# Windowed attention and a routed expert layer on one core: send indices on VectorE, integer return rows, weight splits inside the attention steps

### What does this kernel compute?

```python
x = layernorm(x + attention(x))          # 16 heads of 8, keys within 16 tokens; x is (4, 512, 128)
xt = x.reshape(2048, 128)
gate_logits = xt @ Wg + bg               # 8 experts
top_v, top_i = top_k(gate_logits, 2)
expert_label = one_hot(top_i, 8).sum(axis=1)
seq = cumsum(expert_label, axis=0) * expert_label
valid = (seq > 0) & (seq <= 320)         # capacity of an expert
flat_idx = where(valid, arange(8) * 320 + seq - 1, 8 * 320)
disp = zeros(8 * 320 + 1, 128).at[flat_idx].set(xt)[:-1].reshape(8, 320, 128)
h = silu(disp @ W1) * (disp @ W2)        # (128, 512) each per expert
out = h @ W3
y = (softmax(top_v)[:, :, None] * out[top_i, slot of the token]).sum(axis=1)   # 0 beyond the capacity
x = layernorm(x + y)
```

### What does the change do?

- The two chosen experts of a token come from `max_index` on VectorE instead of comparisons and reductions. `base` starts at 320 e - 1, so the count of `RK` plus `base` is at once the row; VectorE writes it as an integer, compares it with the last row of its expert, and copies it by predicate over a table that holds the rows for tokens beyond the capacity. GpSimd makes no indices any more.
- The return rows are stored as integer bits in the rows that are scattered, so the scatter back takes its indices from `xe` itself, and `ret` and its two conversions per expert are gone. The load of expert e from 4 on waits for the scatters back of expert e - 4.
- ScalarE makes one high part in each of the steps 6 to 29, GpSimd one of its twelve low parts in each of the steps 19 to 30; VectorE's twelve stay behind the steps.
- Tiles 6 to 9 are routed as two groups of two. GpSimd sends one tile per step up to step 35 and all that is ready from step 36 on (before: two per step from step 32, then 0, 2, 4, 0, all).
- The low part of the exponentials in the last unit goes from VectorE to GpSimd, and ScalarE takes the exponential of the logit gap one step earlier.

```diff
-GROUPS = [(0, 2), (2, 4), (6, 4), (10, 2), (12, 2), (14, 2)]
+GROUPS = [(0, 2), (2, 4), (6, 2), (8, 2), (10, 2), (12, 2), (14, 2)]
-SENDS_LAST = [0, 2, 4, 0, 2 * NT]
-
-LOW_P_GP = [n for n in range(SPU * (NU - 1)) if n % SPU != 3]
+SENDS = {s: 1 for s in range(SPU * (NU + 1))}
+
+LOW_P_GP = [n for n in range(SPU * NU) if n % SPU != 3 or n >= SPU * (NU - 1)]
-SPLIT_ACT = 8
+SPLIT_FROM = 6
...
+    f[:, P + SM_IOTA:P + SM_IOTA + E] = np.arange(E)
+    f[:, P + SM_BASE:P + SM_BASE + E] = CAP * np.arange(E) - 1
...
+        f[:, P + SM_DUMP + k * NT:P + SM_DUMP + (k + 1) * NT] = (E * CAP + k * T + token).astype(np.int32).view(np.float32)
...
+    d[:, D + 1] = (2 * T + np.arange(E * CAP)).astype(np.int32).view(np.float32)
...
-                    sp.wait_ge(ret_done, 2 * (e - 3))
+                    sp.wait_ge(returned[e % 2], 48 * ((e - 4) // 2 + 1))
...
-            def prepare_indices(i):
-
-                n = GROUPS[i][1]
-                f = flat[:, :, 0:n]
-                gp.wait_ge(label_done, i + 1)
-                link(gp.tensor_scalar(f, pos[:, :, 0:n], -float(CAP), float(E * CAP), ALU.mult, ALU.add))
-                link(gp.tensor_tensor(f, f, table(SM_FLAT, i), ALU.subtract))
-
-            def send_indices(i):
-
-                first, n = GROUPS[i]
-                f, v, sl, ix = flat[:, :, 0:n], valid[:, :, 0:n], slot[:, :, 0:n], index[:, :, first:first + n]
-                gp.wait_ge(slot_done, i + 1)
-                gp.tensor_tensor(f, f, sl, ALU.add).then_inc(gp_chain, 1)
-                steps[0] += 1
-                link(gp.tensor_scalar(v, sl, float(CAP), 1.0, ALU.is_le, ALU.mult))
-                link(gp.tensor_tensor(f, f, v, ALU.mult))
-                link(gp.tensor_tensor(f, f, table(SM_DUMP, i), ALU.add))
-                gp.tensor_copy(ix, f).then_inc(index_done, 1)
+            def await_group(i):
+
                 gp.wait_ge(index_done, i + 1)
                 gp.wait_ge(rows_done, i + 1)
                 gp.wait_ge(x2b_done, i + 1)
...
-                for what, i in after_step(s - 2):
-                    if what == "LG":
-                        prepare_indices(i)
+                if SPLIT_FROM + SPLIT_VE < s <= SPLIT_FROM + 3 * E:
+                    w_split_third(s - SPLIT_FROM - 1)
...
-                now = 1 if s < SPU * NU else 2 if s < SPU * (NU + 1) else SENDS_LAST[min(s - SPU * (NU + 1), 4)]
-                for rows_of in to_send[:now]:
-                    send(*rows_of)
+                now = SENDS.get(s, 2 * NT)
+                for i, t, k in to_send[:now]:
+                    if t == 0 and k == 0:
+                        await_group(i)
+                    send(i, t, k)
                 to_send = to_send[now:]
-
-            for n in range(SPLIT_VE, 3 * E):
-                w_split_third(n)
...
-                gp.wait_ge(ret_done, 2 * (e + 1))
...
-                        back, bass.IndirectOffsetOnAxis(ap=ret[0:n, e % 4, j:j + 1], axis=0),
+                        back, bass.IndirectOffsetOnAxis(ap=xe[0:n, e % 4, j, D + 1:D + 2].bitcast(I32), axis=0),
...
-                for what, i in after_step(s - 2):
+                for what, i in after_step(s - 1):
                     if what == "LG":
                         act.wait_ge(gap_done, i + 1)
...
-            for n in range(SPLIT_ACT, 3 * E):
-                w_high(n)
...
-                link(ve.tensor_tensor(w, g.unsqueeze(1).to_broadcast(both),
-                                      top[:, 0:n, 0:2].rearrange("p t k -> p k t").unsqueeze(3).to_broadcast(both), ALU.is_equal))
-                link(ve.tensor_tensor(w, w, rev.unsqueeze(1).to_broadcast(both), ALU.mult))
-                for k in range(2):
-                    link(ve.tensor_reduce(pos[:, k, 0:n], w[:, k], AX, ALU.max))
-                    link(ve.tensor_tensor(pick[:, k, 0:n], pos[:, k, 0:n].unsqueeze(2).to_broadcast([P, n, E]),
-                                          rev.to_broadcast([P, n, E]), ALU.is_equal))
-                    if k == 0:
-
-                        link(ve.scalar_tensor_tensor(out=w[:, 1], in0=pick[:, 0, 0:n], scalar=-2.0 * E, in1=w[:, 1],
-                                                     op0=ALU.mult, op1=ALU.add))
+                link_all([ve.max_index(which[:, t, :], top[:, t, :], lg[:, t, :]) for t in range(n)])
+                chosen = which[:, 0:n, 0:2].rearrange("p t k -> p k t")
+                link(ve.tensor_tensor(pick[:, :, 0:n], chosen.unsqueeze(3).to_broadcast([P, 2, n, E]),
+                                      small[:, SM_IOTA:SM_IOTA + E].unsqueeze(1).unsqueeze(1).to_broadcast([P, 2, n, E]),
+                                      ALU.is_equal))
                 ve.tensor_tensor(label[:, 0:n], pick[:, 0, 0:n], pick[:, 1, 0:n], ALU.add).then_inc(label_done, 1)
+                link(ve.tensor_scalar(last[:, :, 0:n], chosen, float(CAP), float(CAP - 1), ALU.mult, ALU.add))
...
+                with nc.allow_low_precision("integers below 2**24"):
+                    ve.tensor_reduce(row[:, :, 0:n], w, AX, ALU.add).then_inc(row_done, 1)
+                ve.wait_ge(row_done, i + 1)
+                link(ve.tensor_tensor(fits[:, :, 0:n], row[:, :, 0:n], last[:, :, 0:n], ALU.is_le))
+                for k in range(2):
+                    ins = ve.copy_predicated(index[:, k, first:first + n], fits[:, k, 0:n], row[:, k, 0:n])
+                ins.then_inc(index_done, 1)
...
-                if e >= 4:
-                    ve.wait_ge(returned[e % 2], 48 * ((e - 4) // 2 + 1))
-                ve.wait_ge(xe_in[e % 4], 32 * (e // 4 + 1))
-                ve.tensor_copy(ret[:, e % 4, 0:2], xe[:, e % 4, 0:2, D + 1]).then_inc(ret_done, 1)
-                ve.tensor_copy(ret[0:64, e % 4, 2:3], xe[0:64, e % 4, 2, D + 1:D + 2]).then_inc(ret_done, 1)
...
 def split_in(s):
 
-    n = s // SPU
-    return n if s % SPU == SPU - 1 and n < SPLIT_ACT else None
+    n = s - SPLIT_FROM
+    return n if 0 <= n < 3 * E else None
```

More of the change, by code:

```diff
@@ L28 @@
 I32 = mybir.dt.int32
+U32 = mybir.dt.uint32
 P = 128
@@ L54 @@
 STEPS = SPU * (NU + 3)
-SENDS_LAST = [0, 2, 4, 0, 2 * NT]
-LOW_P_GP = [n for n in range(SPU * (NU - 1)) if n % SPU != 3]
+SENDS = {s: 1 for s in range(SPU * (NU + 1))}
+LOW_P_GP = [n for n in range(SPU * NU) if n % SPU != 3 or n >= SPU * (NU - 1)]
 HEADS = [{"ve": [0], "act": [2], "gp": [1, 3]}, {"ve": [0], "act": [1, 2], "gp": [3]}]
-SPLIT_ACT = 8
+SPLIT_FROM = 6
 SPLIT_VE = 12
-SM_ROW, SM_REV, SM_TOK, SM_DUMP, SM_FLAT, SM = 0, 4, 12, 28, 60, 92
+SM_ROW, SM_IOTA, SM_BASE, SM_TOK, SM_DUMP, SM = 0, 4, 12, 20, 36, 68
 LAG = 3
@@ L103, in constants @@
     f[:, P + SM_ROW:P + SM_ROW + HG] = (p[:, None] % 32) // HD == np.arange(HG)
-    f[:, P + SM_REV:P + SM_REV + E] = E - np.arange(E)
+    f[:, P + SM_IOTA:P + SM_IOTA + E] = np.arange(E)
+    f[:, P + SM_BASE:P + SM_BASE + E] = CAP * np.arange(E) - 1
     token = p[:, None] + P * np.arange(NT)
@@ L107, in constants @@
     for k in range(2):
-        f[:, P + SM_DUMP + k * NT:P + SM_DUMP + (k + 1) * NT] = E * CAP + k * T + token
-        f[:, P + SM_FLAT + k * NT:P + SM_FLAT + (k + 1) * NT] = E * CAP + k * T + token + 1
+        f[:, P + SM_DUMP + k * NT:P + SM_DUMP + (k + 1) * NT] = (E * CAP + k * T + token).astype(np.int32).view(np.float32)
     c["c_f32"] = f
     d = np.zeros((E * CAP, ROW), np.float32)
-    d[:, D + 1] = 2 * T + np.arange(E * CAP)
+    d[:, D + 1] = (2 * T + np.arange(E * CAP)).astype(np.int32).view(np.float32)
     c["c_disp"] = d
@@ L150, in layer_kernel @@
         ident, small = f32c[:, 0:P], f32c[:, P:P + SM]
+        base = small[:, SM_BASE:SM_BASE + E]
+        index = small[:, SM_DUMP:SM_DUMP + 2 * NT].rearrange("p (k t) -> p k t", k=2).bitcast(I32)
         stats = sb("stats", [P, 4, 6], F32)
@@ L196, in layer_kernel @@
         top = sb("top", [P, TR, E], F32, actx)
-        pos = sb("pos", [P, 2, TR], F32, actx)
+        which = sb("which", [P, TR, E], U32, actx)
         label = sb("label", [P, TR, E], BF16, actx)
         seq = sb("seq", [P, TR, E], F32, actx)
[L200 to L203, removed]
+        row = sb("row", [P, 2, TR], I32, actx)
+        last = sb("last", [P, 2, TR], F32, actx)
+        fits = sb("fits", [P, 2, TR], U32, actx)
         gap = sb("gap", [P, TR], F32, actx)
@@ L206, in layer_kernel @@
         wgt = sb("wgt", [P, 2, TR], F32, actx)
-        index = sb("index", [P, 2, NT], I32, actx)
         zero = sb("zero", [P, D], F32, actx)
@@ L221, in layer_kernel @@
         ye = sb("ye", [P, 2, 3, D], F32, ectx)
-        ret = sb("ret", [P, 4, 3], I32, ectx)
         y01 = sb("y01", [P, B, 2, TR, D], F32, ectx)
@@ L280, in layer_kernel @@
         gap_done, egap_done, label_done = map(sem, ("gap_done", "egap_done", "label_done"))
-        slot_done, index_done, rows_done, return_rows = map(sem, ("slot_done", "index_done", "rows_done", "return_rows"))
+        row_done, index_done, rows_done, return_rows = map(sem, ("row_done", "index_done", "rows_done", "return_rows"))
         sent = [sem(f"sent{i}") for i in range(len(GROUPS))]
```

(70 more changed lines are left out.)

### Where does the old version spend its time?

The page is one execution under the profiler, slowest core; times in us unless marked ns, Lnnn a source line. Parts: engine busy times, 40 slices in busy tenths (PEclk is TensorE's granted clock), DMA queues, the critical chain, the costliest instruction groups (busy, mean ns, idle before and its releaser), DMA issues.

```text
span 284.3 us, 5090 instructions
## 1 busy us (share of the span) xinstructions
PE 176.8 (62%) x1680; PEld 137.4 (48%) x1680; DVE 203.4 (72%) x649; ACT 127.6 (45%) x261; POOL 150.9 (53%) x203
## 2 busy tenths in 40 slices
PE   1348969779795796979665522003399999991000
PEld 1024637457563574757454411003299999980000
DVE  1336498998999989998989864843966777771382
ACT  3225665836465363746333201930146666550034
POOL 8036343633274752578345676889901453347382
PEclk9999577955559575555955555555569999996555
DMA  6368499857002590001000010113001111001744
GB/s 178 123 194 222 149 271 335 259 144 247 0 25 80 132 306 21 3 9 30 11 30 20 19 53 25 39 36 95 0 1 29 52 56 55 24 23 42 213 108 126
DMA packets 30249, 26.90 MB, mean 95 GB/s; under 512 B 2704, under 2 KB 26512, under 8 KB 30096
## 3 DMA queue, kind: packets, MB, share of 16 engines
q1 hardware_dynamic: 26160, 22.09, 26.5%
q0 software_dynamic: 1792, 3.44, 3.7%
q10 hardware_dynamic: 2272, 1.05, 1.3%
HBM read 16.84 MB, written 11.06 MB: 98 GB/s over the span
## 4 chain that ended last, share of the span: by engine, by line
DVE 32%; issue 21%; POOL 18%; PE 10%; DMA 8%; ACT 4%; SPq 3%; ACTq 1%; POOLq 0%; DVEq 0%
POOL returned L548 8%; POOL dispatched L500 7%; DVE oc L755 5%; DVE nmax L836 3%; DVE ret L900 3%; DVE vx_lo L729 2%; SPq L363 2%; DVE qx L736 2%; DMA y<-returned 2%; DVE x2a L877 2%; DVE qk_lo L722 1%; DMA qk_bias<-w_proj 1%; PE s_bank L969 1%; PE s_bank L975 1%; PE t_bank L995 1%
## 5 line engine op out<-in xcount | busy, mean ns | idle before, releaser
L320 POOL TENSOR_TENSOR p_lo<-p,p_hi 128x512 f16<-128x512 f32 x21 | 24.3, 1160 | 30.8 <-ACT p_hi L622 26.5
L548 POOL DMA_INDIRECT returned<-ye,ret x24 | 22.6, 940 | 34.1 <-DVE ye L909 28.9
L621 ACT ACTIVATE p<-t_bank 128x512 f32<-128x512 f32 x32 | 19.0, 592 | 38.3 <-PE t_bank L995 38.2
L755 DVE TENSOR_TENSOR oc<-o_bank,rden 32x64 f32<-32x64 f32 x128 | 28.0, 219 | 1.6
L990 PE MATMUL t_bank<-mT,aux 96*128 96x128 bf16 x128 | 18.2, 291 | 14.3 <-DVE mT L833 14.3
L836 DVE TENSOR_REDUCE nmax<-s_bank 128x8 f32<-128x512 f32 x32 | 21.8, 685 | 5.5 <-PE s_bank L975 5.0
L665 ACT ACTIVATE gate<-s_bank 128x320 f32<-128x320 f32 x32 | 14.0, 437 | 23.2 <-PE t_bank L1129 23.2
L919 DVE TENSOR_TENSOR h<-gate,t_bank 128x320 f32<-128x320 f32 x32 | 15.4, 483 | 12.6 <-ACT gate L665 12.6
L465 POOL TENSOR_SCALAR qx<-q,f32c 96x512 f16<-96x512 f16 x24 | 16.8, 707 | 12.7 <-DMA q<-qk_parts 12.5
L969 PE MATMUL s_bank<-half 32*128 32x512 bf16 x32 | 16.8, 525 | 9.7 <-DMA k<-qk_parts 7.6
L1012 PE MATMUL o_bank<-vx_hi,p_hi 128*128 128x66 f16 x128 | 21.5, 232 | 1.4 <-DVE p_lo L320 1.1
(11 more groups left out here) (153 smaller groups left out, 607.8 us busy)
## 6 DMA issues: line engine op xcount, KB each, us to landing
w_raw<-W SPq DMA_DIRECT2D x24, 256.0 KB, 5.3
qk_parts<-qk_hi SPq DMA_DIRECT2D x8, 256.0 KB, 2.2
returned<-zero SPq DMA_DIRECT2D x1, 2048.0 KB, 13.8
y<-returned SPq DMA_DIRECT2D x8, 256.0 KB, 4.5
q<-qk_parts SPq DMA_DIRECT2D x12, 128.0 KB, 2.8
k<-qk_parts SPq DMA_DIRECT2D x12, 128.0 KB, 2.9
dispatched<-c_disp SPq DMA_DIRECT2D x1, 1300.0 KB, 7.7
xe<-dispatched SPq DMA_DIRECT2D x8, 130.0 KB, 2.2
```

The costliest lines, as they stand in the source:

```text
L320: engine.tensor_tensor(p_lo[:, n % 2, :], p32[:, n % 2, :], p_hi[:, n % 2, :], ALU.subtract).then_inc(p_lo_done[n % 2], 1)
L548: gp.indirect_dma_start(back, bass.IndirectOffsetOnAxis(ap=ret[0:n, e % 4, j:j + 1], axis=0), ye[0:n, e % 2, j, :], None).then_inc(returne ...
L755: ins = ve.tensor_tensor(oc[lanes, u % 2, first:second + 1:second - first], num, rden[lanes, n % 2].unsqueeze(3).to_broadcast([QB, 2, NG, ...
```

### How fast was the old version?

| | us |
|---|---|
| median of 3 runs (lowest, highest) | 288.57 (287.61, 288.64) |
| the profiled execution | 286.11 |
| its span | 284.3 |
| busy: VectorE (DVE) | 203.4 |
| busy: TensorE (PE) | 176.8 |
| busy: GpSimd (POOL) | 150.9 |
| busy: ScalarE (ACT) | 127.6 |

### What happened to the run time?

The edit cost 4.5% of the run time.

| | before | changed |
|---|---|---|
| median, us (lowest, highest) | 288.09 (287.54, 288.64) | 301.47 (300.0, 304.56) |
| ratio to before, 95% interval | 1 | 1.0447 (1.0398 to 1.0497) |
| the profiled execution, its span, us | 286.11, 284.3 | 301.64, 299.8 |
| busy in the span: VectorE, TensorE, GpSimd, ScalarE, us | 203.4, 176.8, 150.9, 127.6 | 209.5, 191.4, 142.4, 127.5 |

The change makes the kernel 4.5% slower. The two traces are best cut at events that both have: VectorE's transposes of the heads (`at`, one per unit, eight in all), TensorE's first transposes of an expert's rows, and GpSimd's last scatter back.

A forecast was written before the change was run, and what follows sets the result against it. It took GpSimd to bound the kernel from about 150 us to the first expert. Gains 3.5 + 4.6 + 1.5 less 1 and 3 gave 5.6, rounded to 6 us: 282.5 us, 8 in 10 between 276 and 289.

The forecast's parts named there:

- what GpSimd's moved splits cost: In attention: twelve low parts on GpSimd, 1.2 us each, mostly fit in gaps; 3 us charged for VectorE operations held up.
- the strongest way to the other side: In attention: each of twelve splits holds VectorE its whole 1.2 us, 14 us instead of 3, time about 293 us.
- the 8.86 us copy: VectorE's integer copy of the first return rows, beside GpSimd's weight splits; TensorE idles 4.63 us behind it, 4.6 counted as gain.
- ScalarE's high parts: In attention: sixteen more high parts, 8.41 us on ScalarE, busy 28.5 of 60 us, so most moved work fits in gaps.
- The stall at the first experts: TensorE's idle time behind VectorE's integer copy of the first return rows; its removal was to save 4.6 us.
- The tail: Last scatters before the experts: 3.5 us and 1.5 us gained from index operations removed, 1 us lost on VectorE's end.
- the last group's index operations: Seven GpSimd operations ahead of the last four scatters: 4.2 us removed, some 0.7 us back on VectorE, 3.5 in the sum.
- the earlier groups against the four later scatters: Earlier groups' index operations, about 3 us each, go; four more scatters at step 36 cost about 5 us; net gain 1.5.
- 1 us lost on VectorE: A 1 us loss on VectorE's end, set against the gains from index operations removed from GpSimd.

### Why was the prediction wrong?

It forecast 282.5 us, faster; measured were 301.47 us, slower than 288.09 by a ratio of 1.0447 (1.0398 to 1.0497). The main cause is that GpSimd's weight splits, put into the attention steps, hold VectorE's operations whose operands are all in SBUF. With the splits alone put back behind the steps the stretch between the first and the eighth transpose of the heads fell from 128.8 to 117.4 us, and the kernel took 293.94 us, 7.5 us less; the rest went in a first transpose 1.7 us later and 2.6 us more behind the eighth.

- **The step that failed most: what GpSimd's moved splits cost.** The forecast argued that GpSimd was busy only 32 of 60 us in attention, that most of the moved work fits in gaps, and charged 3 us for VectorE operations held up. Measured, it is 11.4 us for twelve splits, close to the 14 us that the forecast gave as the strongest way to the other side. GpSimd's gaps were there; but what counts is whether VectorE, which had few gaps (busy 54.7 of 60 us), can work beside a split. The trace of before held the answer: the 8.86 us copy next to GpSimd's splits was priced as a gain of the removal, while only 3 us were charged where the splits went.
- **ScalarE's high parts fit, but their data had to be there.** The forecast put all 8.4 us of ScalarE's moved work into gaps. With the GpSimd splits put back and ScalarE's high parts left in the steps, the stretch between the transposes took 117.4 us against 115.8 before, so that is right to 1.6 us. What the forecast left out is when the parts land: step 8 asks for the third one at 42 us, behind fills of 1.3 and 2 MB in the same queue, and ScalarE stood 7.7 us. The first transpose came 5.6 us late; with the fills behind the seventh part the kernel took 297.64 us, 3.8 us less.
- **The stall at the first experts went, and another wait took its place.** The forecast counted 4.6 us for TensorE's idle time behind the integer copy. That is gone, but the forecast passed over the diff's other half: since the scatters back now read their indices from the row buffers, these are free only when the scatters have landed. With four buffers that is too late for TensorE, twice, 4.1 us in all, and the granted clock fell behind both waits; so the stretch of the experts, 66.5 us before, took 68.0 us (66.1 and 66.2 us in two other kernels with four buffers) and gained nothing. With eight buffers the kernel took 295.77 us, 5.7 us less, and the stretch 59.9 us.
- **The tail was right.** The forecast took 3.5 us for the last group's index operations, 1.5 us for the earlier groups against the four later scatters, and 1 us lost on VectorE, 4 us together; from the eighth transpose to the first expert's rows it went from 31.4 to 26.2 us, and to 27.7 to 27.9 us in three other kernels with the same code there. The single terms were not tested apart.
- **That the three repairs together first gave less than their sum is the same cause again.** With the splits behind the steps, the fills later and eight buffers the kernel took 288.78 us, because VectorE's last weight splits met GpSimd's: one 0.68 us operation took 15.57 us. With a single wait that puts GpSimd's splits behind VectorE's it took 279.62 us, 9.2 us less, for the same work. This is also the plainest proof that GpSimd's splits hold VectorE, since order alone was changed.

Not separated is how much of the 11.4 us comes from scatters and other GpSimd operations that happen to follow a split without a gap; the 3.39 us operation sat beside a scatter, a low part of the exponentials and a weight split in a row. The granted clock was lower too (0.51 between the transposes in the changed kernel, 0.57 with the splits put back, 0.61 before), but it does not set the length: at 0.55 with eight buffers and the splits left in the steps the stretch took 129.1 us, and at 0.56 in the kernel of 279.62 us, with the splits behind the steps, 117.2 us.

### What carries over to other kernels?

Idle time of GpSimd was no free room for tensor operations here, with VectorE the full engine beside it: price such a move by VectorE's operations between SBUF tensors that will run at the same time, and read them off by duration, not by idle time, since held time is shown as busy. Before work is moved to an earlier step, look when its data lands in the queue's order; and when a copy is removed that took data out of a buffer, ask who reads the buffer now and until when.

### What did the runs show of the hardware?

- A held operation of VectorE can wait for a whole row of GpSimd's operations, and need not. One, 0.68 us undisturbed, took 15.57 us beside twelve of GpSimd's in a row (14.67 us), and the integer copy before took 8.86 us. But with the splits put behind VectorE's, three operations of VectorE (`h_lo`) were let in between GpSimd's splits, which followed each other without a gap, and took 0.78 to 0.95 us instead of 0.48. The section "Who interferes with whom" of the Trainium skill's "SBUF — State Buffer" says that who starts first has the pair of ports for the whole instruction; the `h_lo` lines agree, the 15.57 us do not. What decides between the two is open.
- The hold works the other way too: the three of GpSimd's splits that were due when those `h_lo` ran took 1.54 us instead of 1.26. Scatters show it in part: of the changed kernel's last four, all beside VectorE's weight splits, two took 1.24 and 1.50 us and two 0.96 and 0.95, as they do alone.
- Held time is recorded as busy time: with the splits moved out of the steps VectorE's busy time in the stretch fell from 120.8 to 108.8 us for the same operations.
- Behind a wait of TensorE of 2 us among the experts the granted clock may fall, and need not: in the changed kernel it went from 2.4 to 1.2 GHz behind both waits (1.9 and 2.2 us, mean of the stretch 0.88), in three other kernels with four buffers behind one of two. With eight buffers, without such waits, it stayed at 2.4 GHz from its first rise to the stretch's last microseconds (0.93). The same 336 matmuls took 57.3 us in the first and 53.2 us in the last.
